# Attention scores of a graph-attention layer: weights held in four 32-column strips of TensorE, tokens streaming, instead of tokens held and two weight columns streaming

## The chip, the core and the metric

One core of one Trainium2 chip runs the whole kernel. The metric is the device time of one execution in microseconds (us), as the median of several runs. Where times of single instructions are spoken of, they come from one profiled execution of the kernel before.

## What is computed

Eight batches of 2048 nodes with 256 features go through one layer: a graph attention and a mixture of experts, each added to its input. Cut to what matters here:

```python
def gnn(x, adj, W, a):                       # x is the layer-normed input
    h = x @ W
    s1, s2 = h @ a[:256, 0], h @ a[256:, 0]  # two scores for each node
    e = leaky_relu(s1[:, :, None] + s2[:, None, :], 0.2)
    attention = softmax(where(adj > 0, e, -9e15), axis=-1)
    return elu(attention @ h)
x = x + gnn(layernorm(x), adj, W, a)
x = x + top2_of_6_experts(layernorm(x))
```

The change touches the two scores s1 and s2 alone. They need a product of every token with a 256 x 2 matrix (W times a, with the mean taken out), which the kernel calls `wac`.

## The kernel before, in words

The program has two stages. The attention stage (`attend_stage`, up to about 1070 us) computes attention, residual, router and the lists of the experts; the expert stage (`expert_stage`) runs the experts over those lists. The change lies in the attention stage alone.

**Halves and slots.** The stage walks over 16 halves G of 1024 query nodes (two to a batch). An even half is the first of its batch, an odd half the second. Each half has 16 slots s, one to a block of 128 key nodes. Every engine's program is written out by hand as `for G: for s:`, with the side work of other halves at fixed slots.

**The main work of a slot.** DVE (`weigh`, L992) makes a 128x1024 block of weights q. ACT (`to_hi`, L788) rounds it to the high part, DVE (`to_lo`, L999) makes the low part, and PE (`step`, L623) multiplies both with the node features in 12 products of 512 columns. PE waits for `lo_ready` at the start of each slot. DVE and ACT may be ahead of PE by a ring of five blocks (`PRING`): `to_lo(n)` needs PE to be done with block n - 5.

**Side work.** PE projects the finished half (`project`, L636, into the PSUM banks z0 and z1 in turn), turns the normalised rows for the router (`turn_rows`, L652, banks X0 and X1), runs the router's two layers (L659, L666), and counts ranks of the tokens within their experts (`count_ranks`, L673 to L680, into the bank X1). DVE reads these banks: `add_bias` (L1128) reads the router's logits, `ranks` (L1193, L1196) reads the ranks, and `row_copy` (L1061) reads the row terms that PE turned (`turn_rows_terms`, L692).

**The scores.** While a batch is worked on, the scores of the next one are made in its even half. SP loads the transposed tokens in eight pieces of 256 into two buffers `xT` (L408), a piece ahead. At the slots 6 to 9, PE takes two pieces a slot: for each 128 tokens and each half k of the features a product that holds 128x128 of the tokens and streams the two columns of `wac` (`scores`, L686), 16 tiles x 2 for a batch. Float32 products run as two records each, a load and a product for each. They leave the scores in the bank X1 with the token on the partition. At slot 11 of the even half DVE copies them (`score_copy`, L1022) before anything else of that slot:

```python
                    if s == 11 and even:
                        score_copy(bn)
                    if s == 11 and exists(G - 3):
                        ranks(G - 3)
```

The odd half then uses them: `token_rstd`, `score`, `score_top` at its slots 1 and 2, a reduction over the partitions on POOL, the exponentials on ACT, and `turn_rows_terms` on PE at slot 9, which DVE's `row_copy` at slot 11 waits for. The first batch's scores are made ahead of the loop from other buffers, and the change leaves those as they are. The last batch (halves 14 and 15) has no next one, so no scores are made in it.

## Time and profile before

| what | us |
|---|---|
| median of three runs | 1841.03 (1840.86 to 1844.64) |
| profiled execution, its own time | 1841.91 |
| its span, first to last instruction | 1839.9 |
| PE busy | 1701.5 (92%) |
| DVE busy | 1547.8 (84%) |
| ACT busy | 1260.8 (69%) |
| mean granted clock of PE | 0.975 |

The profile gives, for each engine, the time in which at least one of its instructions was under way. A product of PE lasts longer than its distance to the next, since products are pipelined; so costs on PE are read from the start of one group to the start of the next. The timeline merges neighbours of one kind into a row: its start, how long the group lasted, the engine, the line, output and inputs, their shapes, how many, and in brackets how long the engine had been idle before it and what ended that. The granted clock is 1.00 at 2.4 GHz and 0.50 at 1.2 GHz.

### The profile page before, as it was taken

How to read it: one execution, taken by the hardware profiler on the slowest of the kernel's cores; microseconds unless marked ns; L12 is line 12 of the kernel's file. 1: busy time of each engine (PE TensorE's matmuls, PEld its weight loads, DVE VectorE, ACT ScalarE, POOL GpSimd, SP SyncE). 2: the span in 40 equal slices, each digit the busy share in tenths (PEclk: the TensorE clock that was granted, in tenths of full speed). 3: DMA queues.
4: the chain of work that ended last, by engine and by line, in shares of the span. 5: the costliest groups of instructions: out<-in, count | busy, mean ns of one | idle time of the engine just before them, and what ended most of it. 6: DMA issues, size and time to landing. Idle time of an engine off the chain costs nothing. (4 is left out here: it accounts for less than half of the span.)

```text
span 1839.9 us, 31087 instructions
## 1 busy us (share of the span) xinstructions
PE 1701.5 (92%) x8828; PEld 1407.0 (76%) x8829; DVE 1547.8 (84%) x3584; ACT 1260.8 (69%) x2098; POOL 802.1 (44%) x580
## 2 busy tenths in 40 slices
PE   3999999999999999999999983989999999999994
PEld 3777777778778778778778863878888888888884
DVE  4899889789788887987989876878888888888883
ACT  3367578468477586685777652868878778788883
POOL 1000004224324413412522356777667677666775
PEclk9999999999999999999999986999999999999997
DMA  7743324324324334234233256566656566565664
GB/s 241 230 150 100 119 70 137 116 93 150 112 100 139 122 115 143 95 118 141 92 110 107 84 170 236 121 110 115 120 98 125 99 107 121 99 124 95 115 92 51
DMA packets 156874, 224.56 MB, mean 122 GB/s; under 512 B 14448, under 2 KB 131824, under 8 KB 156784
## 3 DMA queue, kind: packets, MB, share of 16 engines
q1 hardware_dynamic: 104080, 152.64, 25.8%
q0 software_dynamic: 52704, 70.83, 21.9%
q8 instruction: 44, 0.72, 0.2%
q14 instruction: 46, 0.38, 0.1%
HBM read 131.53 MB, written 91.87 MB: 121 GB/s over the span
## 5 line engine op out<-in xcount | busy, mean ns | idle before, releaser
L623 PE MATMUL acc<-arena 128*128 128x512 f32 x3072 | 787.1, 408 | 48.6 <-DVE arena L999 44.3
L623 PEld LDWEIGHTS acc<-arena 128*128 128x128 f32 x3072 | 577.5, 191 | 200.8 <-DVE arena L999 51.7
L1704 POOL DMA_INDIRECT out<-bytes,token x280 | 466.3, 1665 | 197.7 <-issue 106.6
L563 POOL DMA_INDIRECT lists<-xrow,pos x224 | 287.5, 1284 | 584.8 <-DVE xrow L1214 519.9
L788 ACT ACTIVATE arena<-q,faint 128x1024 fp32r<-128x1024 f32 x256 | 294.5, 1150 | 235.2 <-DVE q L992 231.8
L992 DVE SCALAR_TENSOR_TENSOR q<-r_row,bent,bytes 128x1024 f32<-128x1024 f32 x256 | 325.5, 1272 | 2.3 <-DMA r_row<-row_terms 2.1
L999 DVE SCALAR_TENSOR_TENSOR arena<-q,faint,arena 128x1024 fp32r<-128x1024 f32 x256 | 326.0, 1274 | 0.0
L1787 ACT ACTIVATE relu<-ps_a,bias 128x512 f32<-128x512 f32 x280 | 193.4, 691 | 70.4 <-DVE bias L1828 39.1
L1861 DVE TENSOR_TENSOR a_lo<-relu,a_hi 128x512 fp32r<-128x512 f32 x280 | 192.7, 688 | 36.9 <-ACT a_hi L1789 28.9
L1789 ACT ACTIVATE a_hi<-ps_a,bias 128x512 fp32r<-128x512 f32 x280 | 192.0, 686 | 0.0
L1752 PE MATMUL ps_y<-arena,a_hi 128*128 x1120 | 181.9, 284 | 0.0
L1801 ACT ACTIVATE bytes<-ps_y,weight 128x256 f32<-128x256 f32 x280 | 117.8, 472 | 51.8 <-PE ps_y L1752 50.0
L1752 PEld LDWEIGHTS ps_y<-arena,a_hi 128*128 128x128 f32 x1120 | 150.6, 188 | 0.1
L636 PE MATMUL z<-wc,U 128*128 128x258 f32 x496 | 128.2, 381 | 0.0
L1875 DVE SCALAR_TENSOR_TENSOR bytes<-b_cur,weight,bytes 128x256 f32<-128x256 f32 x280 | 119.7, 478 | 5.3 <-ACT bytes L1801 1.6
L1851 DVE TENSOR_TENSOR x_lo<-ps_x,x_hi 128x512 fp32r<-128x512 f32 x140 | 89.9, 684 | 31.4 <-ACT x_hi L1776 31.4
L1752 PE MATMUL ps_y<-arena,a_lo 128*128 x560 | 110.6, 278 | 0.0
L636 PEld LDWEIGHTS z<-wc,U 128*128 128x128 f32 x496 | 94.1, 190 | 17.0
L838 ACT ACTIVATE e<-z,rden 128x256 f32<-128x256 f32 x120 | 56.9, 475 | 70.7 <-DVE rden L1071 70.3
L556 POOL PARTITION_ALL_REDUCE peak<-top x8 | 7.5, 934 | 222.3 <-DVE top L1035 222.1
L1776 ACT ACTIVATE x_hi<-ps_x 128x512 fp32r<-128x512 f32 x140 | 76.1, 600 | 39.7 <-PE ps_x L1721 39.7
L1721 PE MATMUL ps_x<-ident,bytes 128*128 128x128 f32 x560 | 76.3, 280 | 28.5 <-DMA bytes<-lists 19.0
(230 smaller groups left out, 2523.6 us busy)
## 6 DMA issues: line engine op xcount, KB each, us to landing
bytes<-lists SPq DMA_DIRECT2D x70, 520.0 KB, 5.0
xbuf<-x SPq DMA_DIRECT2D x56, 512.0 KB, 4.0
xres<-x SPq DMA_DIRECT2D x32, 512.0 KB, 5.3
xrow<-adjT SPq DMA_DIRECT2D x32, 512.0 KB, 4.5
out<-xres SPq DMA_DIRECT2D x32, 512.0 KB, 3.0
xT_tok<-xT SPq DMA_DIRECT2D x56, 256.0 KB, 3.7
r_row<-row_terms SPq DMA_DIRECT2D x16, 512.0 KB, 4.4
out<-bytes,token POOLq DMA_INDIRECT x280
```

Source lines behind the costliest of these rows:

```text
L563: pool.indirect_dma_start(A["lists"], bass.IndirectOffsetOnAxis(ap=pos_of(g)[:, u, k:k + 1].bitcast(U32), axis=0), rows_of(n)[:, u % QUAD, ...
L623: done = pe.matmul(acc[a][:, :], gs[:, s, cols], ps[:, n % PRING, ins], start=(s == 0 and i == 0), stop=(s == SLOTS - 1 and i == 2), skip_ ...
L636: done = pe.matmul(z_of(n)[:, 0:PW], U[:, k, tile * P:(tile + 1) * P], wc[:, k, :], start=(k == 0), stop=(k == KF - 1))
L788: act.activation(p_hi[:, n % PRING, :], q[:, n % QRING, :], ACT.Identity, bias=faint[:, g // BH % 2, s:s + 1]).then_inc(hi_ready, 1)
L992: dve.scalar_tensor_tensor(q[:, n % QRING, :], r_row[:, ih, :], bent[:, b % 2, s:s + 1], t.adj[:, s, ih * HALF:(ih + 1) * HALF], ALU.max, ...
L999: dve.scalar_tensor_tensor(p_lo[:, n % PRING, :], q[:, n % QRING, :], faint[:, g // BH % 2, s:s + 1], p_hi[:, n % PRING, :].bitcast(F32), ...
L1704: pool.indirect_dma_start(A["out"], bass.IndirectOffsetOnAxis(ap=token[:, s, h, u:u + 1].bitcast(U32), axis=0), y[:, s, h, u, :], None, bo ...
L1752: last = pe.matmul(ps_y[u // 2][:, u % 2, :], a, w, start=(i == 0 and u % 2 == 0), stop=(i == len(products) - 1), skip_group_check=True)
L1787: act.activation(relu[:, i % 2, :], ps_a[h][m][:, :], ACT.Relu, bias=bias[:, s, h, l, m:m + 1]).then_inc(relu_ready, 1)
L1789: act.activation(a_hi[h][:, m, :], ps_a[h][m][:, :], ACT.Relu, bias=bias[:, s, h, l, m:m + 1]).then_inc(ahi_ready, 1)
L1861: dve.tensor_tensor(a_lo[h][:, m, :], relu[:, i % 2, :], a_hi[h][:, m, :].bitcast(F32), ALU.subtract).then_inc(alo_ready, 1)
L1875: dve.scalar_tensor_tensor(y[:, s, h, u, :], b3_cur[:, s, h, :], weight[:, s, h, u:u + 1], y[:, s, h, u, :], ALU.mult, ALU.add).then_inc(y ...
```

## The change

`strip_scores` takes the place of `scores` for the batches after the first. It holds `wac`, padded with zeros to 32 columns, in one of four strips of 32 columns of the array, and streams 64 tokens through it. Four strips take 256 tokens, so a piece is 4 strips x 2 halves of the features. The result has the score on the partition (rows 0 and 1 of each strip's 32) and the token in the column, and fills the bank X1. ACT copies the whole bank to a new buffer `packed` at slot 11 of the even half. PE turns it at slot 12 with four products that hold 128x128 of `packed` and stream eight columns of the identity (`turn_scores`), into free columns of z0. DVE's `score_copy` reads them there at slot 0 of the odd half. The ranks move from X1 to the same columns of z0, and on DVE from slot 11 to slot 12, with what follows from them. Several waits on PE and DVE that guarded X1 go. The host lays `xT` out so that each partition of a piece is one run of 2 KB, where it was two of 1 KB. The diff, cut to its core:

```diff
-        wac = sb("wac", [P, KF, 2], F32)
+        wac = sb("wac", [P, KF, STRIP], F32)
+        packed = sb("packed", [P, QW], F32)
...
-        s_raw = X1[:, 256:256 + 2 * BT].rearrange("p (t s) -> p t s", s=2)
-        rk = X1[:, 0:(HT + 1) * EXPERTS]
+        ASIDE = 288
+        first_scores = X1[:, 256:256 + 2 * BT].rearrange("p (t s) -> p t s", s=2)
+        next_scores = z[0][:, ASIDE:ASIDE + 2 * BT].rearrange("p (t s) -> p t s", s=2)
...
+        def rk_of(g):
+
+            return z[0][:, ASIDE:ASIDE + (HT + 1) * EXPERTS] if g < LAST - 2 else X1[:, 0:(HT + 1) * EXPERTS]
...
+            def strip_scores(b, c):
+
+                pe.wait_ge(xT_in[c % 2], ((b - 1) * 4 + c // 2 + 1) * 16)
+                for k in range(KF):
+                    for j in range(STRIPS):
+                        done = pe.matmul(X1[j * STRIP:(j + 1) * STRIP, c * PIECE:(c + 1) * PIECE], wac[:, k, :],
+                                         xT[:, c % 2, k, j * PIECE:(j + 1) * PIECE], start=(c == 0 and k == 0),
+                                         stop=(k == KF - 1), skip_group_check=True)
+                done.then_inc(s_ready, 1)
+
+            def turn_scores(b):
+
+                pe.wait_ge(scores_copied, b)
+                picks = t.ident[:, :].rearrange("p (j m) -> p j m", m=STRIP)[:, :, 0:2]
+                for q in range(BT // STRIPS):
+                    done = pe.matmul(next_scores[:, q * STRIPS:(q + 1) * STRIPS, :], packed[:, q * P:(q + 1) * P], picks,
+                                     start=(q == 0), stop=True, skip_group_check=True)
+                done.then_inc(scores_turned, 1)
...
+                    if s == 0 and G % 2 == 1 and bn is not None:
+                        pe.wait_ge(norm, bn * NORMS + N_RAW)
...
                         for c in range(2 * (s - 6), 2 * (s - 6) + 2):
-                            pe.wait_ge(xT_in[c % 2], ((bn - 1) * 4 + c // 2 + 1) * 16)
-                            for i in range(2):
-                                done = scores(lambda k: xT[:, c % 2, k, i * P:(i + 1) * P], c * 2 + i, c + i == 0)
-                            done.then_inc(s_ready, 1)
+                            strip_scores(bn, c)
+                    if s == 12 and G % 2 == 0 and bn is not None:
+                        turn_scores(bn)
                     if s == 8 and exists(G - 3):
-                        if exists(G - 2):
-                            pe.wait_ge(turned_copied, (G - 2) * 2 + 1)
                         count_ranks(G - 3)
...
                     if s == 11 and exists(G - 2):
-                        if exists(G - 3):
-                            pe.wait_ge(route, (G - 3) * ROUTES + R_BASE)
-                        if bn is not None:
-                            pe.wait_ge(norm, bn * NORMS + (N_RT if G % 2 else N_RAW))
+                        if bn is not None and G % 2 == 0:
+                            pe.wait_ge(scores_copied, bn)
+                        if bn is not None and G % 2 == 1:
+                            pe.wait_ge(norm, bn * NORMS + N_RT)
                         turn_rows(G - 2, 1)
...
+            def copy_scores(b):
+                act.wait_ge(s_ready, (b + 1) * (BT // 2))
+                act.activation(packed[:, :], X1[:, :], ACT.Copy).then_inc(scores_copied, 1)
...
+                    if s == 11 and G % 2 == 0 and bn is not None:
+                        copy_scores(bn)
...
             def score_copy(b):
-                dve.wait_ge(s_ready, (b + 1) * (BT // 2))
-                dve.tensor_copy(raw_s[:, :, :], s_raw).then_inc(norm, 1)
+                if b:
+                    dve.wait_ge(scores_turned, b)
+                else:
+                    dve.wait_ge(s_ready, BT // 2)
+                dve.tensor_copy(raw_s[:, :, :], next_scores if b else first_scores).then_inc(norm, 1)
...
             def ranks(g):
+                rk = rk_of(g)
                 dve.wait_ge(rank_ready, g + 1)
-                if g % 2 == 0 and g + 3 < HALVES and arriving(g + 3) is not None:
-                    dve.wait_ge(r_turned, arriving(g + 3) + 1)
...
+                    if s == 0 and odd:
+                        score_copy(bn)
+                    if s == 12 and exists(G - 3):
+                        ranks(G - 3)
...
-                    if s == 11 and even:
-                        score_copy(bn)
-                    if s == 11 and exists(G - 3):
-                        ranks(G - 3)
...
-            v = np.asarray(inputs["x"]).reshape(TOKENS, FEAT).T
+            v = np.asarray(inputs["x"]).reshape(TOKENS, FEAT)
+            first = v[:NODES].reshape(BH, HALF, KF, P).transpose(0, 3, 2, 1)
+            rest = v[NODES:].reshape(TOKENS // QW - NODES // QW, STRIPS, 2, PIECE, KF, P).transpose(0, 2, 5, 4, 1, 3)
+            v = np.concatenate([first.reshape(-1), rest.reshape(-1)])
```

PE's order at the slots 9 to 12 of an even half (half 2; the rows begin with the last product group of slot 9). Before:

```order
L623 MATMUL acc<-arena 128x512 x12
L686 MATMUL X<-wac,xT_tok 128x2 x8
L623 MATMUL acc<-arena 128x512 x12
L636 MATMUL z<-wc,U 128x258 x2
L623 MATMUL acc<-arena 128x512 x12
L652 MATMUL X<-ident,xrow 128x128 x8
L623 MATMUL acc<-arena 128x512 x12
L636 MATMUL z<-wc,U 128x258 x2
L623 MATMUL acc<-arena 128x512 x12
```

and with the change:

```order
L635 MATMUL acc<-arena 128x512 x12
L708 MATMUL X<-xT_tok,wac 32x64 x16
L635 MATMUL acc<-arena 128x512 x12
L648 MATMUL z<-wc,U 128x258 x2
L635 MATMUL acc<-arena 128x512 x12
L664 MATMUL X<-ident,xrow 128x128 x8
L635 MATMUL acc<-arena 128x512 x12
L648 MATMUL z<-wc,U 128x258 x2
L718 MATMUL z<-ident,packed 128x8 x4
L635 MATMUL acc<-arena 128x512 x12
```

Each slot's 8 score products become 16 of another shape, and four new ones stand behind slot 12.

DVE's order at the slots 10 to 12 of the even half 4, from `weigh` of slot 10 on, each with the semaphores that it waits for. Before:

```order
L992 SCALAR_TENSOR_TENSOR q<-r_row,bent,bytes 128x1024 [waits lo_ready]
L1011 BN_STATS stats<-xbuf 128x6 [waits x_in0]
L999 SCALAR_TENSOR_TENSOR arena<-q,faint,arena 128x1024 [waits group_done,hi_ready]
L1015 BN_AGGR mv<-stats 128x2 [waits stat_ready]
L1022 COPY raw_s<-X 128x32 [waits s_ready]
L1193 TENSOR_TENSOR rank<-X,base 128x48 [waits rank_ready]
L1196 TENSOR_TENSOR base<-base,X 128x6 [waits route]
L1128 TENSOR_TENSOR logits<-X,br 128x4x6 [waits logits_ready]
L1077 SCALAR_TENSOR_TENSOR e<-e,pos_part 128x1024 [waits e_ready]
L992 SCALAR_TENSOR_TENSOR q<-r_row,bent,bytes 128x1024 [waits lo_ready]
L999 SCALAR_TENSOR_TENSOR arena<-q,faint,arena 128x1024 [waits group_done,hi_ready]
```

and with the change:

```order
L1029 SCALAR_TENSOR_TENSOR q<-r_row,bent,bytes 128x1024 [waits lo_ready]
L1048 BN_STATS stats<-xbuf 128x6 [waits x_in0]
L1036 SCALAR_TENSOR_TENSOR arena<-q,faint,arena 128x1024 [waits group_done,hi_ready]
L1052 BN_AGGR mv<-stats 128x2 [waits stat_ready]
L1168 TENSOR_TENSOR logits<-X,br 128x4x6 [waits logits_ready]
L1117 SCALAR_TENSOR_TENSOR e<-e,pos_part 128x1024 [waits e_ready]
L1029 SCALAR_TENSOR_TENSOR q<-r_row,bent,bytes 128x1024 [waits lo_ready]
L1036 SCALAR_TENSOR_TENSOR arena<-q,faint,arena 128x1024 [waits group_done,hi_ready]
L1127 SCALAR_TENSOR_TENSOR xres<-e,xres 128x1024 [waits xr_in10,elu_ready]
L1232 TENSOR_TENSOR rank<-z,base 128x48 [waits rank_ready]
L1235 TENSOR_TENSOR base<-base,z 128x6 [waits route]
```

The copy of the scores no longer stands at the head of slot 11, and the first wait there is now the one for the router's logits; the ranks stand a slot later.

## Rows read from the trace of the kernel before

**Rows 1.** Page: busy us, share of the span, instructions.
```profile
PE 1701.5 (92%) x8828; PEld 1407.0 (76%) x8829; DVE 1547.8 (84%) x3584; ACT 1260.8 (69%) x2098; POOL 802.1 (44%) x580
```
**Rows 2.** Windows, halves 0, 4, 14; after the length busy us, clock, DMA, GB/s.
```profile
45.20:106.90 61.70, 57.27 (x256) 46.09 (x257) 57.02 (x85) 24.15 (x26) 0.00 (x0) 0.97 0.67 218
289.80:362.80 73.00, 69.73 (x339) 56.57 (x339) 59.47 (x150) 43.42 (x66) 22.76 (x18) 0.95 0.40 125
956.50:1014.80 58.30, 58.25 (x276) 47.42 (x276) 55.31 (x118) 44.14 (x66) 21.32 (x18) 1.00 0.31 103
```
**Rows 3.** Timeline of DVE: scores' copies, halves 4 and 0; end of half 4.
```profile
337.20 0.19 DVE L1022 COPY raw_s<-X 128x32 f32<-128x32 f32 x1 [11.95 <-PE X L686]
...
358.60 1.26 DVE L992 SCALAR_TENSOR_TENSOR q<-r_row,bent,bytes 128x1024 f32<-128x1024 f32 x1
...
85.40 0.19 DVE L1022 COPY raw_s<-X 128x32 f32<-128x32 f32 x1 [4.67 <-PE X L686]
```
**Rows 4.** Timeline of DVE: slot 11 of the odd half 3.
```profile
265.28 0.21 DVE L1193 TENSOR_TENSOR rank<-X,base 128x48 f32<-128x48 f32 x1 [3.73 <-PE X L692]
```
**Rows 5.** Timeline of PE: half 4, start of slot 10 to start of slot 14.
```profile
337.03 3.01 PE L623 MATMUL acc<-arena 128*128 128x512 f32 x12
...
346.60 3.02 PE L623 MATMUL acc<-arena 128*128 128x512 f32 x12 [1.33 <-DVE arena L999]
...
355.32 3.32 PE L623 MATMUL acc<-arena 128*128 128x512 f32 x12
```
**Rows 6.** Timeline of PE: half 14, starts of slots 10 and 14.
```profile
993.14 2.88 PE L623 MATMUL acc<-arena 128*128 128x512 f32 x12
...
1008.01 3.32 PE L623 MATMUL acc<-arena 128*128 128x512 f32 x12
```
**Rows 7.** Timeline of PE: half 2, starts of slots 10 and 14.
```profile
204.03 3.03 PE L623 MATMUL acc<-arena 128*128 128x512 f32 x12
...
221.21 3.32 PE L623 MATMUL acc<-arena 128*128 128x512 f32 x12
```
**Rows 8.** Timeline of PE: the scores of slot 6 in half 4.
```profile
316.06 1.84 PE L686 MATMUL X<-wac,xT_tok 128*128 128x2 f32 x16
317.76 3.00 PE L623 MATMUL acc<-arena 128*128 128x512 f32 x12
```
**Rows 9.** Windows: before and in the first halved stretch, and the last one.
```profile
320.80:324.20 3.40, 3.12 (x21) 2.79 (x21) 3.40 (x10) 2.10 (x5) 0.00 (x0) 1.00 0.65 210
324.20:327.60 3.40, 3.40 (x10) 2.61 (x9) 1.05 (x2) 0.62 (x1) 0.00 (x0) 0.50 0.22 67
...
863.60:866.90 3.30, 3.30 (x9) 2.61 (x8) 0.00 (x0) 0.00 (x0) 0.00 (x0) 0.50 0.87 263
```
**Rows 10.** Timeline of PE, half 14: a projection, what follows it, and ranks.
```profile
989.20 0.34 PE L680 MATMUL X<-sel,ones 128*128 128x42 bf16 x8
...
995.86 1.03 PE L636 MATMUL z<-wc,U 128*128 128x258 f32 x4
996.54 3.09 PE L623 MATMUL acc<-arena 128*128 128x512 f32 x12
```
**Rows 11.** Groups of PE's loads by shape: busy us, mean ns of one.
```profile
L686 PEld LDWEIGHTS X<-wac,xT_tok 128*128 128x128 f32 x448 | 54.8, 191 | 4.4 <-DMA xT_tok<-xT 2.5
...
L692 PEld LDWEIGHTS X<-ident,r_col 128*16 128x16 f32 x8 | 0.7, 88 | 3.2 <-issue 3.0
```
**Rows 12.** Timeline of PE: a product in a 32-column strip, half 3.
```profile
262.05 3.01 PE L623 MATMUL acc<-arena 128*128 128x512 f32 x12
264.90 0.27 PE L692 MATMUL X<-ident,r_col 128*16 128x128 f32 x1
264.93 3.00 PE L623 MATMUL acc<-arena 128*128 128x512 f32 x12
```
**Rows 13.** Copies of a 128x512 bank on ACT; issues of the transposed tokens.
```profile
L826 ACT ACTIVATE U<-acc 128x512 f32<-128x512 f32 x64 | 33.4, 608 | 0.8 <-PE acc L623 0.5
...
xT_tok<-xT SPq DMA_DIRECT2D x56, 256.0 KB, 3.7
```

More of the change, by code:

```diff
@@ L44 @@
 SLOTS = BT
+STRIP = 32
+STRIPS = P // STRIP
+PIECE = P // 2
 STEPS = HALVES * SLOTS
@@ L279, in attend_stage @@
         s_ready = sem("s_ready")
+        scores_copied = sem("scores_copied")
+        scores_turned = sem("scores_turned")
         norm = sem("norm")
@@ L538, in _ @@
             pool.memset(wc[:, :, FEAT + 1:PW], 0.0).then_inc(const_zero, 1)
+            pool.memset(wac[:, :, 2:STRIP], 0.0).then_inc(const_zero, 1)
             pool.memset(e[:, :, :], 0.0).then_inc(zero_ready, 1)
@@ L548, in _ @@
                       allow_small_or_imprecise_dtypes=True).then_inc(const_zero, 1)
-            pool.wait_ge(const_zero, 12)
+            pool.wait_ge(const_zero, 13)
             pool.affine_select(out=tri[:, :], in_=ones[:, :], compare_op=ALU.is_gt, fill=0.0, base=0,
@@ L685, in scores @@
                 for k in range(KF):
-                    done = pe.matmul(s_raw[:, tile, :], source(k), wac[:, k, :], start=(first and k == 0),
+                    done = pe.matmul(first_scores[:, tile, :], source(k), wac[:, k, 0:2], start=(first and k == 0),
                                      stop=(k == KF - 1), skip_group_check=True)
                 return done
+            def strip_scores(b, c):
[13 more added lines that the diff above has]
+                done.then_inc(scores_turned, 1)
             def turn_rows_terms(b):
@@ L692, in turn_rows_terms @@
                 pe.transpose(X1[0:BT, P:2 * P], r_col[:, :], t.ident[:, :]).then_inc(r_turned, 1)
-            pe.wait_ge(const_zero, 12)
+            pe.wait_ge(const_zero, 13)
             pe.wait_ge(w_in, 32)
@@ L887, in out_std @@
                 act.activation(std2[:, mine], mv2[:, mine, 1], ACT.Sqrt, bias=eps[:, 0:1]).then_inc(std2_ready, 1)
-            act.wait_ge(const_zero, 12)
+            act.wait_ge(const_zero, 13)
             act.wait_ge(mv_ready, BT)
@@ L1189, in ranks @@
             def ranks(g):
+                rk = rk_of(g)
                 dve.wait_ge(rank_ready, g + 1)
-                if g % 2 == 0 and g + 3 < HALVES and arriving(g + 3) is not None:
-                    dve.wait_ge(r_turned, arriving(g + 3) + 1)
                 dve.tensor_tensor(rank[:, :, :], rk[:, 0:HT * EXPERTS].rearrange("p (u e) -> p u e", e=EXPERTS),
@@ L1237, in _ @@
                 dve.tensor_tensor(wc[:, k, 0:FEAT], w[:, k, 0:FEAT], X0[:, 0:FEAT], ALU.subtract).then_inc(wc_ready, 1)
-                dve.tensor_tensor(wac[:, k, :], w[:, k, FEAT:PW], X0[:, FEAT:PW], ALU.subtract).then_inc(wc_ready, 1)
+                dve.tensor_tensor(wac[:, k, 0:2], w[:, k, FEAT:PW], X0[:, FEAT:PW], ALU.subtract).then_inc(wc_ready, 1)
             for tile in range(QUAD):
@@ L1261, in _ @@
             group_lo(0, 1)
-            dve.wait_ge(const_zero, 12)
+            dve.wait_ge(const_zero, 13)
             dve.wait_ge(small_in, 64)
@@ L1310, in _ @@
                     if s == 12 and exists(G - 3):
-                        positions(G - 3)
+                        places(G - 3)
                     if s == 12 and exists(G - 2):
@@ L1366, in _ @@
                         residual(G - 1, 0)
-                    if s == 11 and exists(G - 3):
-                        places(G - 3)
                     if s == 12 and exists(G - 3):
+                        positions(G - 3)
+                    if s == 13 and exists(G - 3):
                         positions_int(G - 3)
@@ L1917, in build @@
         expert_stage(nc, k, A)
-_INS = [("x", (TOKENS, FEAT), F32), ("xT", (FEAT, TOKENS), F32), ("adjT", (NODES, NODES), I32), ("L0_gnn_W", (FEAT, FEAT), F32),
+_INS = [("x", (TOKENS, FEAT), F32), ("xT", (TOKENS // (2 * P), P, FEAT * 2), F32), ("adjT", (NODES, NODES), I32), ("L0_gnn_W", (FEAT, FEAT), F32),
         ("L0_gnn_a", (2 * FEAT, 1), F32), ("L0_ffn_router_w1", (FEAT, RH), F32), ("L0_ffn_router_b1", (RH,), F32),
@@ L1945 @@
         "x": args["x"].rearrange(tokens, u=QUAD, p=P),
-        "xT_half": args["xT"].rearrange("(k p) (n i) -> n p k i", p=P, i=HALF),
-        "xT": args["xT"].rearrange("(k p) (n i) -> n p k i", p=P, i=2 * P),
+        "xT_half": args["xT"].rearrange("n p f -> (n p f)")[0:NODES * FEAT].rearrange("(n p k i) -> n p k i", p=P, k=KF, i=HALF),
+        "xT": args["xT"].rearrange("n p (k i) -> n p k i", k=KF),
         "adjT": args["adjT"].rearrange("(k p) (h i) -> h k p i", p=P, i=HALF),
```

## The prediction, made before the change was run

> **What bounds the kernel now.** Read the page first: PE is busy 92% of the span and carries the end [rows 1]. All that the change touches lies before 1070 us, so the next view is the attention stage cut into halves. The two halves to compare are 4, which makes the scores of the next batch, and 14, which makes none: 73.0 us against 58.3 us for the same sixteen slots [rows 2]. PE is busy 58.25 of 58.3 us in half 14, so 58 us is what PE needs; half 4 pays 14.7 us for the scores. Where do they go? Three places, each in a view of its own.
>
> First, the products themselves: sixteen records of one slot run from 316.06 to 317.76, 1.70 us, and the load of the product behind them is not covered by a stream, 0.08 us more: 1.78 us a slot, 0.111 us a record, 7.1 us in four slots [rows 8]. A record streams two columns, and a load of 128 columns is all its time.
>
> Second, a wait that the busy shares hide. At slot 11 of half 4 DVE stands 11.95 us for the last scores, which PE makes behind slot 9 [rows 3]. DVE had been ahead of PE; when it goes on, PE has one block left, and PE then idles, 1.33 us at the longest. The price is read from start to start: slots 10 to 13 take 18.29 us in half 4 (337.03 to 355.32) [rows 5], 14.87 us in half 14 [rows 6], 17.18 us in half 2, which has no ranks yet [rows 7]. So 3.4 us a batch are lost in halves 4 to 12, and 2.3 us in half 2.
>
> Third, the clock. The granted clock is 0.50, that is 1.2 GHz, for 3.4 us from 324.2; ahead of it PE was busy 3.12 of 3.40 us, but with the score products of slot 7 among the wide ones [rows 9]. There are seven such stretches in halves 4 to 12, the last from 863.6, all just behind score products, one or two in each of those even halves and none in an odd half or in half 14. PE has work for every us of one (3.40 busy of 3.40), so each costs 1.7 us.
>
> Halves 0 and 1 are another case: DVE is busy 57.02 of 61.70 us there and waits the other 4.67 us for the scores [rows 2, 3]. DVE bounds them.
>
> **The change, part by part.** The sum is made against the profiled execution, 1841.9 us, which is 0.9 us above the median of the runs.
>
> *The wait.* The scores' copy on DVE leaves slot 11. The first wait there is then for the router's logits, which PE makes at slot 8, and PE still has slots 9 and 10 in hand. From that release DVE needs some 21 us for slots 11 to 15 (337.2 to 358.6 in half 4, the same work [rows 3]), and PE over 25 us from the start of slot 9 to the end of slot 15 (14.87 for slots 10 to 13 [rows 6], at least 2.85 for each of the other three [rows 12], 1.3 for strips, 0.9 for the turn), so DVE stays ahead. ACT takes the wait over: it stands at slot 11 for the strips of slot 9, with one rounding already issued for slot 12, so DVE can finish slot 12 and PE holds three blocks, over 10 us of work, while ACT copies a bank (0.61 us [rows 13]) and rounds. Behind ACT's wait stand only the rounding for slot 13 and an exponential that PE needs after slot 12. DVE's new wait, at slot 0 of the odd half, is for products that PE makes at slot 12; DVE is at most four blocks ahead there, so PE has blocks 13 to 15 left. PE's new wait at that slot is for a DVE copy that stands ahead of the block PE already waited for: nothing. The whole price goes: 2.3 + 5 x 3.4 = 19.3 us. Bounds: 12, if half the idle comes back in another slot, and 19.3.
>
> *The odd halves.* They keep their wait at slot 11: DVE waits 3.73 us for the row terms of PE's slot 9 [rows 4], now at the row copy instead of at the ranks. Taken at nothing, as the same wait ends at the same product.
>
> *The first pair.* DVE's 4.67 us go, since no logits are waited for in half 0. DVE is the bound, so nothing that PE saves there counts again: 4.7 us (bounds 3 and 4.7).
>
> *The strips.* For each of the other six batches 8 pieces x 2 x 4 products, two records each, are 128 records, against 64 of 0.111 us. A record loads 32 columns and streams 64. Load: 191 ns for 128 columns, 88 ns for 16 [rows 11], so 0.92 ns a column and 29 ns for 32. Stream: four projections of 258 columns start 0.68 us before the next product, three gaps of 0.216 us and a short one [rows 10], so 0.84 ns a column and 54 ns for 64. Issue is no limit: eight small bf16 products last 0.34 us together [rows 10]. If streams follow each other, a record costs 54 ns; if those of other strips run beside each other, the load's 29 ns is left. No row shows two products at once, none excludes it, so I take the middle, 41 ns: 5.25 us. The turn adds eight records of a 128-column load, 0.89 us. 7.1 - 5.25 - 0.89 = 1.0 us gained a batch, 6 us. Bounds: 29 ns gives 2.5 us a batch (15 us); 54 ns loses 0.7 (-4 us); load and stream in turn, 83 ns, loses 4.4 (-26 us); 111 ns, if a record costs what it costs now, loses 8 (-48 us).
>
> The Trainium skill speaks on this in "TensorE: Matmul & The Clock Gate", Part 3: three column tiles at once measured 2.38 times faster. By it the streams overlap and the sum would be 9 us better than by my middle.
>
> *The switch.* Each slot goes from the full array to strips and back. One product of the kernel before stands in a 32-column strip already, the turn of the row terms: it starts 0.03 us before the attention product behind it, and 2.85 us after the start of the group ahead, as twelve products take with an uncovered load [rows 12]. So the switch costs nothing that shows, and I take nothing.
>
> The Trainium skill says otherwise in "TensorEngine Tiling (Array Packing)", Key Properties: changing the tiling mode drains the engine. By that rule the sum would be worse, the first rival below; rows 12 speak against it.
>
> *The clock.* Seven stretches x 1.7 us = 11.9 us are at stake. Strips stream 64 columns where two were streamed, but over a quarter of the array; half 14, which has the narrow products of the router and the ranks but no scores, keeps the full clock [rows 2]. Whether a strip counts as work the trace can't say; I take half, 6 us, with bounds -3 (two stretches more) and 11.9.
>
> *The tokens.* The piece two ahead is asked for when its buffer is free, and needed one slot's attention products (2.85 us [rows 12]) and one piece of strips (0.65 us) later: 3.5 us, where it was 3.7; landing takes 3.7 [rows 13]. So PE waits 0.1 to 0.2 us for each of 18 pairs of pieces: 2 us lost. The longer runs of 2 KB may take this back; bounds -5 and 0.
>
> *The rest.* Zeros for `wac` before the loop, the ranks' move by a slot (0.2 us on an engine that is ahead), and the copy on ACT, which has 29 us free in half 4 [rows 2]: nothing.
>
> Sum: 19.3 + 4.7 + 6 + 6 - 2 = 34 us. 1841.9 - 34 = 1807.9 by the profiled execution, 1807 as a median.
>
> **The rivals.** (A) The switch drains. A small product takes up to its whole length, 0.17 to 0.25 us, to leave the array (eight small ones in 0.34 us [rows 10]); six batches x 4 slots x 2 switches x 0.2 us = 10 us: 1817. For it: those products end long after they start. Against it: rows 12. One in ten.
>
> (B) DVE takes over in the even halves. It is busy 59.5 us of half 4 [rows 2], and PE would need 58.3 + 5.25 + 0.9 + 0.3 = 65. That leaves DVE 5.5 us for the wait for the logits at slot 11, and they come about halfway through today's 11.95 us [rows 3], since PE makes them at slot 8 and the last scores at slot 9. If the half ends 2 us later for it, six halves give back 12 us and the clock its 6: 1825. It decides if DVE is behind at the end of slot 15. Two in ten.
>
> (C) Strips run beside each other and the clock stays full: +9 us and +6 us, 1792. For it: a strip that leaves three quarters of the array free. Fifteen in a hundred.
>
> (D) Slower. A record in a strip costs no less than a full one, since load and stream of narrow products do not overlap, or each waits for the strip before: at 111 ns, the six batches lose 48 us and the tokens' wait goes: 19.3 + 4.7 - 48 + 6 = -18, so 1859. It decides above 85 ns a record, where 6 x 128 records, 0.77 us for each ns, eat up 28 us of other gains and the (7.1 - 0.89) x 6 = 37 us of today's products. For it: 83 ns if load and stream come in turn, near that point. Against it: every load of this trace but those behind short products is covered by the stream ahead. Eight in a hundred.
>
> (E) The waits are only moved: ACT's stall costs what DVE's did, or the copy is not what held PE. Then 19 us are missing: 1826, with the clock as now 1832. The start-to-start times of rows 5 and 6 speak against it. Seven in a hundred, more than half of it with no change at all as the end.
>
> **How the numbers follow.** The forecast (1797 to 1817, its own range by 29 and 54 ns and the clock's bounds) has 0.40; A 0.10, B 0.20, C 0.15, D 0.08, E 0.07. I name 1807. The range from 1788 to 1831 leaves out D and the ends of C and E. A measurement of this kernel tells 0.2%, 3.7 us, from no change. Faster by more: all but D and part of E, 0.88; within: 0.04; slower: 0.08.
>
> **What would show it.** Right: DVE's wait for scores gone from slot 11, and a wait of ACT for the strips in its place; slots 10 to 13 of half 4 in 15 to 16 us from start to start (the turn included); sixteen products, 32 records, of a slot in about 1.3 us (0.9 to 1.7); fewer than seven halved stretches; half 4 in about 65 us, the odd halves as before. Wrong: strips above 2.8 us a slot (D), a gap of more than 0.1 us around them (A), PE idle on DVE at slots 13 to 15 (B).

## The result, and the profile after the change

The changed kernel takes 1788.43 us (1787.79 to 1789.84, four runs), the kernel before 1840.94 us beside it: a ratio of 0.9712, 95% interval 0.9694 to 0.9731. The profiled execution took 1789.84 us with a span of 1788.0 us, 51.9 us less than the span of before. Forecast were 1807 us and a gain of 34 us. The direction and the places were right, and the sum was too small by a third: the time stands at the very end of the range that was named, 1788 to 1831 us.

From the page of the changed kernel: busy us, share of the span and instructions of each engine.

```profile
PE 1663.1 (93%) x9332; PEld 1369.2 (77%) x9333; DVE 1547.1 (87%) x3584; ACT 1264.4 (71%) x2105; POOL 799.8 (45%) x581
```

PE has 504 records more than in [rows 1] and is busy 38 us less. Windows of the changed kernel, halves 0, 4 and 14, columns as in [rows 2]:

```profile
44.10:101.00 56.90, 51.50 (x329) 40.49 (x329) 56.90 (x86) 24.52 (x27) 0.00 (x0) 1.00 0.74 237
278.20:341.30 63.10, 62.65 (x410) 50.01 (x411) 59.89 (x150) 44.39 (x68) 23.25 (x18) 1.00 0.46 145
903.30:961.60 58.30, 58.28 (x275) 47.40 (x276) 54.79 (x118) 44.11 (x66) 20.98 (x18) 1.00 0.31 103
```

Half 4 went from 73.0 to 63.1 us, half 0 from 61.7 to 56.9 with DVE busy all of it, and half 14, which the change doesn't touch, has the same 58.3. Where the 9.9 us of half 4 lie is read on PE's timeline from slot 6 to slot 14 (start, length, and in brackets the idle time before):

```profile
304.58 0.65 PE L708 MATMUL X<-xT_tok,wac 128*32 128x64 f32 x32
305.17 3.01 PE L635 MATMUL acc<-arena 128*128 128x512 f32 x12
308.11 0.78 PE L708 MATMUL X<-xT_tok,wac 128*32 128x64 f32 x32
...
312.96 0.43 PE L708 MATMUL X<-xT_tok,wac 128*32 128x64 f32 x16 [0.24 <-DMA xT_tok<-xT]
313.60 0.43 PE L708 MATMUL X<-xT_tok,wac 128*32 128x64 f32 x16 [0.20 <-DMA xT_tok<-xT]
...
315.12 3.01 PE L635 MATMUL acc<-arena 128*128 128x512 f32 x12
318.06 0.65 PE L708 MATMUL X<-xT_tok,wac 128*32 128x64 f32 x32
318.64 3.01 PE L635 MATMUL acc<-arena 128*128 128x512 f32 x12
...
329.58 0.95 PE L718 MATMUL z<-ident,packed 128*128 128x8 f32 x8
330.39 3.00 PE L635 MATMUL acc<-arena 128*128 128x512 f32 x12
...
334.54 3.33 PE L635 MATMUL acc<-arena 128*128 128x512 f32 x12
```

Three things are to be seen. Slots 10 to 13 take 15.90 us from start to start (318.64 to 334.54), 18.29 in [rows 5], and the 1.03 us over [rows 6] are nearly all the turn. A visit to the strips, 32 records, is over 0.58 us after it starts; slot 9 as a whole takes 3.52 us (315.12 to 318.64), 0.67 more than its twelve attention products take [rows 12]. The sixteen records of before took 1.70 [rows 8]. And in slot 8 PE waits twice for tokens, 0.44 us together; in this half of the kernel before it had waited once, 0.28 us in slot 7.

The waits behind it, from the timelines of DVE and ACT in half 4. DVE's 11.95 us of [rows 3] are gone:

```profile
315.30 0.18 DVE L1168 TENSOR_TENSOR logits<-X,br 128x24 f32<-128x24 f32 x1 [1.60 <-PE X L678]
...
336.63 0.15 DVE L1062 COPY raw_s<-z 128x32 f32<-128x32 f32 x1
```

```profile
318.78 0.60 ACT L836 ACTIVATE packed<-X 128x512 f32<-128x512 f32 x1 [5.51 <-PE X L708]
```

ACT stands 5.51 us instead, and nobody waits for it.

Worked out from the starts of all slots in both traces, for the six even halves 2 to 12 together and as time over the same slots of half 14:

```
                        before   changed
slots 6 to 9             54.3     24.6    29.7 less
slots 10 to 13           19.4      6.3    13.1 less
slot 15                   3.8      0.0     3.8 less
half 0                                     4.8 less
odd halves 3 to 13                         0.7 less
ahead of half 0 and behind half 14         0.2 more
```

That is 51.9 us. Slot 15 had a wait in the kernel before that no row ahead of the prediction shows, at the start of half 5:

```profile
362.79 3.00 PE L623 MATMUL acc<-arena 128*128 128x512 f32 x12 [0.55 <-ACT U L826]
```

The granted clock falls to 0.50 once in halves 2 to 12, where it fell seven times. Windows of the changed kernel, in that stretch and ahead of it:

```profile
565.00:568.40 3.40, 3.40 (x10) 2.69 (x9) 3.40 (x4) 0.00 (x0) 0.00 (x0) 0.54 0.97 327
561.60:565.00 3.40, 2.70 (x54) 2.16 (x53) 1.65 (x5) 0.87 (x1) 0.00 (x0) 1.00 0.29 90
```

The slice ahead holds 54 products, strips among them, and PE is busy 2.70 of its 3.40 us.

### The profile page after: what moved, and what is told of

Same layout as the page of the kernel before. It is cut to its first block and busy times, and to the rows that moved or that the text cites. A ratio compares the mean times of both kernels' runs of the same rounds, so it can differ in the third digit from the quotient of the medians.

```text
span 1788.0 us, 32074 instructions
## 1 busy us (share of the span) xinstructions
PE 1663.1 (93%) x9332; PEld 1369.2 (77%) x9333; DVE 1547.1 (87%) x3584; ACT 1264.4 (71%) x2105; POOL 799.8 (45%) x581
## 5 line engine op out<-in xcount | busy, mean ns | idle before, releaser
L635 PE MATMUL acc<-arena 128*128 128x512 f32 x3072 | 774.9, 404 | 30.4 <-DVE arena L1036 28.2
L635 PEld LDWEIGHTS acc<-arena 128*128 128x128 f32 x3072 | 571.2, 189 | 173.1 <-DVE arena L1036 28.1
L1760 PE MATMUL ps_x<-ident,bytes 128*128 128x128 f32 x560 | 76.3, 280 | 29.1 <-DMA bytes<-lists 19.3
```

Of the source, the lines that this page charges most:

```text
L635: done = pe.matmul(acc[a][:, :], gs[:, s, cols], ps[:, n % PRING, ins], start=(s == 0 and i == 0), stop=(s == SLOTS - 1 and i == 2), skip_ ...
```

## The experiments

The theory after the result: DVE's wait at slot 11, the first pair, the strips' products and the clock each gave their part, and the products gave more than forecast since products in different strips run beside each other. The rivals were other shares of the same 52 us: the host's new layout, a change of order alone, a part that the strips only seemed to have. The first five kernels take one part each. Four of them ran on one chip, with runs of the kernel before beside them (1838.05 us); e3 ran on another, with e6 to e8 (before: 1839.29 us).

**e1_old_products** is the changed kernel with the two-column products of before; ACT and DVE copy their results later, as the change has it, and the tokens have their old layout again (two runs of 1 KB).

```diff
-                            strip_scores(bn, c)
-                    if s == 12 and G % 2 == 0 and bn is not None:
-                        turn_scores(bn)
+                            pe.wait_ge(xT_in[c % 2], ((bn - 1) * 4 + c // 2 + 1) * 16)
+                            for i in range(2):
+                                done = scores(lambda k: xT[:, c % 2, k, i * P:(i + 1) * P], c * 2 + i, c + i == 0)
+                            done.then_inc(s_ready, 1)
...
-                act.activation(packed[:, :], X1[:, :], ACT.Copy).then_inc(scores_copied, 1)
+                act.activation(packed[:, 0:2 * BT], X1[:, 256:256 + 2 * BT], ACT.Copy).then_inc(scores_copied, 1)
```

> The changed kernel with the old score products in it: 128x128 tokens held, two columns streamed, results in X1; ACT copies 128x32 of them at slot 11 and DVE takes them at slot 0 of the odd half, so the moved wait is there without strips and without the turn. Theory (the wait, the strips and the clock are three separate gains, and the wait alone is worth 19 us in slots 10 to 13, 4 us at the end of the even halves and 5 us in the first half): 1813 us, slots 10 to 13 of half 4 in about 15 us, and all seven halved clock stretches still there, since the two-column products cause them. Rival 1 (ACT's new wait costs what DVE's did, and the strips brought the gain): 1830 us or more. Rival 2 (the wait, not the products, let the clock fall): no more than two halved stretches and 1801 us.

Measured: 1811.26 us, ratio 0.9854 (0.9837 to 0.9870). On PE's timeline of half 4, the starts of slots 9, 10 and 14 with the last visit of the old products:

```profile
324.11 1.84 PE L699 MATMUL X<-wac,xT_tok 128*128 128x2 f32 x16
325.81 3.03 PE L635 MATMUL acc<-arena 128*128 128x512 f32 x12
...
340.81 3.33 PE L635 MATMUL acc<-arena 128*128 128x512 f32 x12
```

Slots 10 to 13 take 15.00 us (14.87 in [rows 6]) and the old products their 1.70 us still. So the waits end without the strips: 26.8 us are gone against the kernel before on the same chip (31.9 us between the spans of the two profiled executions). The strips are worth the other 22 us (1811.3 against 1789.5 of the kernel e2 on the same chip), the clock's part included. The clock fell in three stretches, one of them of double length, where the expectation had it either as before or gone: with the wait away, but two-column products kept, four lengths of seven are left.

**e5_wait_back** puts the wait alone back, and nothing else: DVE stands at slot 11 until the strips are done.

```diff
+                    if s == 11 and even:
+                        dve.wait_ge(s_ready, (bn + 1) * (BT // 2))
```

> The changed kernel with the wait alone put back: DVE waits at slot 11 of the even halves for the last strips, and does nothing with them there. Theory (the wait empties the ring of blocks): PE idles on DVE at slots 11 to 13 of the even halves again, 2.3 to 3.4 us a batch plus some 3 us in the first half, 1806 to 1812 us. Rival (the wait was harmless, and the even halves got shorter by the products): 1788 us.

Measured: 1808.32 us, ratio 0.9832 (0.9816 to 0.9848), 18.9 us above the kernel e2 below, which ran on the same chip and is as fast as the changed one. DVE's and PE's timelines in half 4:

```profile
326.12 0.18 DVE L1168 TENSOR_TENSOR logits<-X,br 128x24 f32<-128x24 f32 x1 [5.25 <-PE X L708]
```

```profile
325.98 3.01 PE L635 MATMUL acc<-arena 128*128 128x512 f32 x12
...
335.20 3.01 PE L635 MATMUL acc<-arena 128*128 128x512 f32 x12 [1.43 <-DVE arena L1036]
...
343.99 3.33 PE L635 MATMUL acc<-arena 128*128 128x512 f32 x12
...
351.69 3.00 PE L635 MATMUL acc<-arena 128*128 128x512 f32 x12 [0.75 <-ACT U L861]
```

A wait of 5.25 us on an engine that is busy 60 us of 63 in the changed kernel lets PE idle 1.43 us at slot 12 (slots 10 to 13: 18.01 us, 2.1 more) and 0.75 us at slot 0 of the odd half, where ACT's copy of `acc` comes late (slot 15 is 0.9 us longer). This second place stood in the trace of before too, and the forecast had passed over it. The first pair has its wait back too: half 0 takes 62.2 us.

**e2_strip_by_strip** exchanges two loops, so that a strip's products follow each other before the next strip begins.

```diff
-                for k in range(KF):
-                    for j in range(STRIPS):
+                for j in range(STRIPS):
+                    for k in range(KF):
```

> The changed kernel with the two loops of the strips exchanged: all products of one strip follow each other, then the next strip. Theory (products of different strips run beside each other only where they are neighbours in the program, since starts are in order and one strip's streams of 54 ns follow each other): the 32 records of a slot take 1.0 to 1.7 us instead of 0.65, 1798 to 1815 us. Rival (the strips are queues of their own, or the order is made elsewhere): 0.65 us a slot as now and 1788 us.

Measured: 1789.45 us, ratio 0.9737 (0.9721 to 0.9753). The visit at 318.54 of its timeline has its next product 0.62 us later, 0.58 in the changed kernel. The 1.0 to 1.7 us of its theory didn't come: the order among the strips doesn't matter at this size, two products to a strip.

**e3_short_runs** gives the tokens the old layout, two runs of 1 KB a partition.

```diff
-("xT", (TOKENS // (2 * P), P, FEAT * 2), F32)
+("xT", (FEAT, TOKENS), F32)
...
-        "xT": args["xT"].rearrange("n p (k i) -> n p k i", k=KF),
+        "xT": args["xT"].rearrange("(k p) (n i) -> n p k i", p=P, i=2 * P),
```

> The changed kernel with the transposed tokens as in the kernel before, two runs of 1 KB for each partition of a piece (tokens still in the order of the strips). Theory (the longer runs shorten the first loads by about 1 us and the landings by 0.1 us, no more): 1789 to 1791 us, PE waiting a little longer for pieces. Rival (the layout is a main part of the gain beyond the forecast): 1795 us or more.

Measured: 1791.98 us, ratio 0.9733 (0.9699 to 0.9767). By the ratios that is 4 us more than the changed kernel, by the medians of two chips 3.6, and the intervals don't tell it from nothing. What the trace shows is the landing of a piece, 4.0 us in the median where the changed kernel has 3.6; slots 6 to 9 cost 25.0 us over half 14, where they cost 24.6.

**e4_rows_early** asks what the same kind of wait costs in the odd halves, which the change left alone: the row terms are turned behind slot 7, not behind slot 9.

```diff
-                    if s == 9 and G % 2 == 1 and bn is not None:
+                    if s == 7 and G % 2 == 1 and bn is not None:
                         if exists(G - 2):
```

> The changed kernel with PE's turn of the row terms at slot 7 of the odd halves instead of slot 9. Theory (in the odd halves DVE's wait at slot 11 for that turn costs what the wait for the scores cost in the even ones: slots 10 to 15 take 3.1 us more in each odd half with a next batch than in half 14): about 19 us less, 1769 us, PE idle on DVE at slots 11 to 13 gone. Rival (DVE has more to do in those slots and would stop PE without the wait as well): 1780 us or more.

Measured: 1769.44 us, ratio 0.9619 (0.9603 to 0.9635). PE's three waits in half 3 of the changed kernel, and its window:

```profile
257.62 3.03 PE L635 MATMUL acc<-arena 128*128 128x512 f32 x12 [0.35 <-DVE arena L1036]
...
262.62 3.03 PE L635 MATMUL acc<-arena 128*128 128x512 f32 x12 [1.10 <-DVE arena L1036]
...
266.85 3.03 PE L635 MATMUL acc<-arena 128*128 128x512 f32 x12 [0.33 <-DVE arena L1036]
```

```profile
216.90:278.20 61.30, 59.29 (x276) 46.99 (x275) 53.19 (x121) 46.37 (x76) 5.82 (x5) 1.00 0.25 84
```

and the window of half 3 with the row terms early:

```profile
217.00:275.30 58.30, 58.30 (x277) 47.14 (x275) 52.74 (x120) 46.41 (x76) 5.35 (x5) 1.00 0.27 89
```

PE is busy every us of it, and DVE's wait of 3.66 us for the row terms, the one of [rows 4], is gone. Six odd halves give 3 us each from start to start. It is the same fault as in the even halves, in the half that the change passed by.

The next two kernels go to PE's waits for tokens. **e6_three_buffers** holds three pieces of tokens, not two; `packed` lies in the first of the three to make room, and SP waits for the turn before it loads there.

```diff
-        xT = sb("xT_tok", [P, 2, KF, 2 * P], F32)
+        xT = sb("xT_tok", [P, 3, KF, 2 * P], F32)
-        packed = sb("packed", [P, QW], F32)
+        packed = xT[:, 0, :, :].rearrange("p k i -> p (k i)")
...
+                n = (b - 1) * 8 + c
+                sp.wait_ge(s_ready, max(BT // 2, BT // 2 + n - 2))
+                sp.dma_start(xT[:, n % 3, :, :], A["xT"][b * (BT // 2) + c]).then_inc(xT_in[n % 3], 16)
```

> The changed kernel with three buffers for the pieces of tokens instead of two (the packed scores use the first of them, to make room), so that a piece is asked for up to one slot earlier. Theory (now that a slot's strips take 0.65 us, PE waits for pieces: the strips' visits of half 4 cost 3.8 us where 2.7 would do, and 3 us are lost in the first half): 4 to 8 us less, 1780 to 1784 us, the waits for pieces at slot 8 gone. Rival (the waits are hidden by the blocks in hand or the transfers are limited by bandwidth): 1788 us.

Measured: 1783.3 us, ratio 0.9682 (0.9654 to 0.9710), where before took 1839.29 us. Half 4 has 62.2 us, 0.9 less. The visit of slot 8 on PE's timeline stands whole, without a wait:

```profile
312.50 0.65 PE L712 MATMUL X<-xT_tok,wac 128*32 128x64 f32 x32
313.09 0.20 PE L689 MATMUL z<-sel,tri 128*128 128x48 bf16 x1
```

**e7_both** has this and the early row terms together.

> Three buffers for the pieces and the turn of the row terms at slot 7, both on the changed kernel. If the two gains are separate they add up: 19 + 6 us less, 1763 us. If PE meets DVE's own pace in the shorter halves (DVE is busy 59.5 us of an even half and 55 us of an odd one), less than the sum: 1768 us or more.

Measured: 1764.61 us, ratio 0.9583 (0.9556 to 0.9610). The two gains add up.

The last question was the size of the strips' term. **e8_visits** puts products that nobody reads into the middle of four slots of each pair of halves: 8, 16, 32 and 64 records, spread over the four strips.

```diff
+                        if a == KF and 2 <= g < LAST - 1:
+                            for r in range({(0, 14): 1, (0, 15): 2, (1, 1): 4, (1, 2): 8}.get((g % 2, s), 0)):
+                                for j in range(STRIPS):
+                                    pe.matmul(X1[j * STRIP:(j + 1) * STRIP, 0:PIECE], wac[:, 0, :],
+                                              wc[:, 0, j * PIECE:(j + 1) * PIECE], start=True, stop=True,
+                                              skip_group_check=True)
```

> The changed kernel with four more visits of strips for each batch, whose products nobody reads: 8, 16, 32 and 64 records of 32 held and 64 streamed columns in the middle of PE's slots 14 and 15 of the even and 1 and 2 of the odd halves. It prices a visit as a fixed part and a part for each record. Theory (four strips stream at once and each turn to strips and back empties the array): 14 ns a record and about 0.2 us for each visit on top, so 0.3, 0.4, 0.65 and 1.1 us. Rival (no cost of the switch, records cost more): the four visits in proportion to their records.

Measured: 1804.53 us, one run. By how much each slot is longer than the same slot of the changed kernel, the same in six halves: 0.460 us for 8 records, 0.602 for 16, 0.815 for 32, 1.258 for 64. From 16 to 64 that is 13.7 ns a record, a quarter of the 54 ns that 64 columns take, and 0.35 to 0.38 us that a visit costs whatever it holds. The theory had the record right and put that fixed part at 0.2.

**e9_shapes** varies the strips and the columns, and **e10_short_visits** goes down to one product, through the same added lines with this table (strips, columns, products):

```diff
+                            strips, width, count = {(0, 1): ((0,), 64, 8), (0, 2): ((1,), 64, 8), (0, 14): ((0, 1), 64, 8),
+                                                    (0, 15): ((0, 1, 2, 3), 64, 8), (1, 1): ((0, 1, 2, 3), 32, 8),
+                                                    (1, 2): ((0, 1, 2, 3), 128, 8), (1, 14): ((0, 1, 2, 3), 64, 4),
+                                                    (1, 15): ((0,), 64, 1)}.get((g % 2, s), ((0,), 64, 0))
```

```diff
+                            strips, width, count = {(0, 1): ((0,), 64, 2), (0, 2): ((0,), 128, 1), (0, 14): ((1,), 64, 1),
+                                                    (0, 15): ((0, 1), 64, 2), (1, 1): ((0,), 64, 4), (1, 2): ((3,), 64, 1),
+                                                    (1, 14): ((0, 1, 2, 3), 64, 4), (1, 15): ((1,), 64, 2)
```

> The changed kernel with eight visits of strips whose products nobody reads, each in the middle of a slot without real ones, priced by the slot's length against the changed kernel: 16 records of 64 streamed columns in strip 0 alone, in strip 1 alone, in strips 0 and 1 in turn, in all four in turn; 16 records of 32 and of 128 columns in all four; 8 records in all four; and 2 records in strip 0. Theory (each strip streams by itself, 0.84 ns a column, beside the others; the fixed 0.3 to 0.4 us of a visit is the switch): one strip 54 ns a record, 0.86 us and the fixed part; two strips half of that; four strips 0.22 us and the fixed part, 0.60 us in all; 32 columns half of that for each record, 128 columns twice; 2 records cost nearly the whole fixed part. Rival 1 (records start at a fixed pace of 14 ns, whatever they stream): 32 and 64 columns cost the same. Rival 2 (the fixed part belongs to strips away from the first one, as the product in strip 0 of the kernel before showed none): strip 0 alone has none, strip 1 has it.

> As e9_shapes, with shorter visits: one product (2 records) in strip 1 and in strip 3, one of 128 columns in strip 0, two products in strip 0, in strip 1 and in strips 0 and 1, four in strip 0, and the 8 records in four strips of e9_shapes once more (0.46 us). In e9_shapes every visit of 8 records or more cost 0.35 to 0.40 us beyond the longest strip's streams, and one product in strip 0 cost 0.05 us in all. Theory A (one product is not enough to be counted as a switch, whatever the strip; the fixed part comes with the second one): 0.05 to 0.1 us for each single one, 0.45 us and more for each pair. Theory B (strip 0 alone is free of it for few products): strips 1 and 3 cost 0.4 us for one product already.

Measured: 1822.98 and 1811.55 us, one run each. PE's timeline of e9, half 4, with sixteen records in strip 0 alone, in strip 1 alone, in strips 0 and 1 in turn, and in all four:

```profile
291.46 1.08 PE L641 MATMUL X<-wc,wac 128*32 128x64 f32 x16
292.47 3.02 PE L644 MATMUL acc<-arena 128*128 128x512 f32 x12
295.42 1.08 PE L641 MATMUL X<-wc,wac 128*32 128x64 f32 x16
296.44 1.65 PE L644 MATMUL acc<-arena 128*128 128x512 f32 x6
...
346.04 0.64 PE L641 MATMUL X<-wc,wac 128*32 128x64 f32 x16
346.61 1.66 PE L644 MATMUL acc<-arena 128*128 128x512 f32 x6
...
350.45 0.43 PE L641 MATMUL X<-wc,wac 128*32 128x64 f32 x16
350.81 2.58 PE L644 MATMUL acc<-arena 128*128 128x512 f32 x10
```

To the next product these take 1.01, 1.02, 0.57 and 0.36 us. Slots lengthened by

```
e9   16 records of 64 columns: strip 0 1.242, strip 1 1.237, strips 0 and 1 0.782, four strips 0.590
     four strips, 16 records: of 32 columns 0.502, of 128 columns 0.827;  8 records of 64: 0.461
     strip 0, one product (2 records), odd slot 15: 0.054
e10  one product: strip 0 with 128 columns 0.583, strip 1 0.427, strip 3 0.460, strips 0 and 1 one each 0.462
     strip 0, two products 0.566, four products 0.796;  four strips, 8 records 0.468
     strip 1, two products, odd slot 15: 0.179
```

One rule gives nearly all of them: the streams of the fullest strip, 0.84 ns a column, and 0.32 to 0.40 us. Sixteen records in one strip: 16 x 54 ns = 0.86, and 0.38. One product of 128 columns: 0.21, and 0.37. A fixed pace of issue falls with the column counts, and e10 fits neither of its two expectations cleanly: the fixed part comes with the first product, in strip 0 as in the others, and doesn't grow with their number. The two values of odd slot 15 are 0.4 us too low by that rule, and PE had 0.4 us to spare in this slot (it takes 0.40 us more than slot 15 of half 14), so a short visit hides there.

Where the fixed part lies can be read from the loads. A visit of slot 9 in half 4 of the changed kernel, on the timeline of PEld, TensorE's loads of what it holds:

```profile
318.06 0.49 PEld L708 LDWEIGHTS X<-xT_tok,wac 128*32 128x32 f32 x32 [0.35 <-issue]
```

The 32 loads are over in 0.49 us, 15 ns each, though one lasts 109 ns: loads of different strips run beside each other. PE's and PEld's timelines of e10, half 4, one product (two records) in strip 1:

```profile
342.27 0.40 PE L644 MATMUL acc<-arena 128*128 128x512 f32 x1
342.60 0.30 PE L641 MATMUL X<-wc,wac 128*32 128x64 f32 x2
342.83 0.50 PE L644 MATMUL acc<-arena 128*128 128x512 f32 x1
```

```profile
342.60 0.14 PEld L641 LDWEIGHTS X<-wc,wac 128*32 128x32 f32 x2 [0.36 <-issue]
342.82 0.30 PEld L644 LDWEIGHTS acc<-arena 128*128 128x128 f32 x2
```

Among full-width products the next load starts 2 to 4 ns after the product ahead, under its stream. Here it does not, either way: the strip's load starts 0.33 us after the last full product, where full products follow each other in 0.23, and the full load starts 0.15 us after the strip's second record (342.68), which streams 0.054. All 96 added visits of e9 and e10 show it. That is 0.1 us on each side in which nothing is loaded and no stream is left, some 0.2 us of the 0.32 to 0.40 (an estimate from these starts); the rest is the time of loads that no stream covers.

The load behind the product of [rows 12] shows no such gap:

```profile
264.90 0.19 PEld L623 LDWEIGHTS acc<-arena 128*128 128x128 f32 x1
```

It starts 2 ns after that product. Whatever the engine does at a change to strips and back, it did not do it there.

**e11_change_again** and **e12_both_again** are the changed kernel and e7_both once more, with five runs each on one chip.

> The changed kernel itself once more, on the same chip as the next one. 0.971 of the kernel before.

> The kernel of e7_both once more (three buffers, row terms at slot 7), on the same chip as the changed kernel: 0.958 of the kernel before, 24 us under the changed kernel.

Measured: 1789.16 us (ratio 0.9703, 0.9682 to 0.9723) and 1765.38 us (0.9577, 0.9557 to 0.9596), before 1843.83. The version with both edits is 23.8 us under the changed kernel. PE's timeline of e12 in half 4 shows four visits without a wait:

```profile
300.66 0.65 PE L712 MATMUL X<-xT_tok,wac 128*32 128x64 f32 x32
...
304.19 0.65 PE L712 MATMUL X<-xT_tok,wac 128*32 128x64 f32 x32
...
308.58 0.65 PE L712 MATMUL X<-xT_tok,wac 128*32 128x64 f32 x32
...
313.25 0.65 PE L712 MATMUL X<-xT_tok,wac 128*32 128x64 f32 x32
```

## Where the prediction was right, and the step that failed

The wait, the first pair and the places of the rest were forecast. The step that failed is a size, in the term of the strips: a record of the strips was put at 41 ns and took 13.7, so the strips brought 21 us and not 6. The clock (6 forecast, 10.2 measured) and slot 15 (nothing forecast, 3.8 measured) went the same way, the tokens the other.

*The wait*: 19.3 us forecast, 19.4 us gone from slots 10 to 13, and e5, with this wait alone back, loses 18.9 us against e2. By the slots of its profile and the changed kernel's, 5.3 us are lost in half 0 and 2.8 a batch, less than before's 3.9; the strips end sooner, and DVE stands 5.25 us, not 11.95. It was missed that ACT's copy of `acc` comes late behind the same wait (e1 has no loss at slot 15, e5 has it again): 3.8 us more, to be seen in before as the 0.55 us of PE idle at the start of half 5. The step "Bounds: 12, if half the idle comes back in another slot, and 19.3" looked for a loss in other slots after the change, not for one that was there already.

*The first pair*: 4.7 forecast, 4.8 measured.

*The strips*: 6 us forecast. This is the term that was mis-sized, at the sentence "No row shows two products at once, none excludes it, so I take the middle, 41 ns". A record costs 13.7 ns (e8), under the bound of 29 ns, which assumed that loads follow each other. They don't (32 in 0.49 us), and what is left is a quarter of the stream. The forecast's own sign, 0.9 to 1.7 us for the 32 records of a slot, was missed as well: the next product starts after 0.58 us, and slot 9 is 0.67 us longer. Four visits cost 4 x 0.66 = 2.65 us a batch and the turn about 1.0, where the old products cost 7.1: 3.5 us a batch, 21 us. Rival C was right in its mechanism, and the Trainium skill in "TensorE: Matmul & The Clock Gate", Part 3, had spoken for it, with products in different column tiles at work at once; the runs show 4 strips at four times the pace of one (sixteen records, less the fixed part: 0.86 us against 0.22). Its 1792 us lack the 3.8 us of slot 15.

*The switch*: taken at nothing, and that was wrong, though small. A visit has a fixed 0.22 us (0.66 less 32 x 13.7 ns) at the end of slot 9, and 0.32 to 0.40 where it cuts a slot's stream: 6 x 4 x 0.22 = 5.3 us, half of rival A's price. It lies inside the 21 us above. "TensorEngine Tiling (Array Packing)" of the Trainium skill, Key Properties, has the engine drain on a change of mode; the traces agree in that the next load waits until the streams are over, 0.1 us on each side. What failed here is the reading of [rows 12] as a product in a strip: no row shows that its 16 columns made the engine change, and the load right behind it speaks against it. Why it runs as a full-width product does is open.

*The clock*: 6 us forecast, six of seven stretches gone, 10.2 us. e1 speaks for a part of the two-column products (four lengths with them and no wait), and e5 for little of the wait's own (one stretch with strips and the wait); all the other kernels with strips, e2 to e12, have one or none in halves 2 to 12. These are counts of one execution each, and executions differ: among seven runs of the kernel before on one chip, one with a mean granted clock of 0.972 took 1846.8 us and one with 0.978 took 1837.8, about as much as six stretches of 3.4 us make. So the 10.2 us hold for the two profiled executions, and why a stretch falls where it falls is not settled.

*The tokens*: -2 forecast, about -7 measured (24.6 us in slots 6 to 9, less 6 x 2.65 for the visits and 1.7 for the clock). The working had charged a piece of strips with 0.65 us of cover; a piece takes 0.3, so 3.15 us stand against a landing of 3.6 to 3.7, and 18 pairs wait some 0.4 us each. The error is that of the 41 ns again. e6 gives about 5 us of it back.

*The odd halves and the rest*: nothing forecast, 0.7 us measured. ACT's new wait of 5.51 us cost PE nothing in half 4, so neither E nor B came true; from slot 11 to the end of half 4 PE waits for nothing.

The terms as measured: 19.4 + 3.8 + 4.8 + 21 + 10.2 - 7 + 0.7 - 0.2 = 52.7 us, against 51.9 between the spans.

## What to carry to other kernels

A wait on an engine that isn't the bound is priced at the bound, from start to start of the same slots in a stretch without it, and in every slot until the ring is full again; 5 us on DVE cost 3.0 us on PE in two places here (2.1 in slots 10 to 13, 0.9 in slot 15). When products are narrow on both sides, put what repeats into strips of the array: they then cost a quarter of their streams, and the price to look for is the fixed part of each visit, so few large visits beat many small ones. And when one term gets short, look at once for what it had covered (here the next piece of tokens), and for the same fault in the sister stage (here the odd halves, 3 us each).

## What had not been expected of the hardware

- Records of 64 columns in four strips take 13.7 ns each, loads and streams together, where one strip takes 54 ns a record; 16 records of 32, 64 and 128 columns in four strips took 0.502, 0.590 and 0.827 us.
- The first product in a strip (0, 1 and 3 were tried alone) brings 0.32 to 0.40 us if it cuts a stream of full-width products, 0.22 us between two slots, and the second brings nothing more. Some 0.2 us of it is time in which the next load waits until the streams are over.
- Two-column products over the full array go with stretches of the halved clock (in halves 2 to 12 seven in before, three in e1); products in strips hardly do (one in the changed kernel).
